# Second attention of a two-layer tower: the choice of experts is issued behind the new group's unit instead of behind the rotation

### What is the reference?

```python
# second attention, per sequence; q, k, v, g from x
Qc = running_sums(g * q, hist)
mean_s = 0.5 * (Qc.mean(-1) + k.mean(-1))
std_s = 0.5 * (std(Qc, ddof=1) + std(k, ddof=1))
Qn, Kn = (Qc - mean_s) / (std_s + 1e-6), (k - mean_s) / (std_s + 1e-6)
Qg, Kg = wedge(rope(Qn)), wedge(rope(Kn))
attn = where(causal, Qg @ Kg.T * dh ** -0.5, -inf)
probs = softmax(concat([attn, sink]))
h = h + probs[..., :t] @ v + probs[..., t:] * v_null

# experts
logits = layernorm(h) @ router_w.T + router_b
topk_p, topk_i = top_k(softmax(logits), 2)
gates = sum(one_hot(topk_i) * topk_p)
h = h + sum_e gates[:, e] * (gelu(xn @ w1[e].T + b1[e]) @ w2[e].T + b2[e])
```

### What does the change do?

In each round from t = 4 on, VectorE's `choose(t - 4)` stood behind `rotate(t - 1)`. It now stands behind `units(t)`, ahead of `kind_gate` and `maxima(t - 1)`. In rounds 8 to 11, which have no new group, it thereby stands behind `result(t - 2)` where there is one. No instruction is added or removed, and the other engines' programs are the same.

```diff
                     for t in range(1, NG + 4):
                         if 1 <= t <= NG:
                             rotate(t - 1)
-                        if 4 <= t <= NG + 3:
-                            if t == 4:
-                                dve.wait_ge(s_ids, 16)
-                            choose(t - 4)
                         if t < NG:
                             row_spread(t)
                             moments(t)
...
                             result(t - 2)
                         if t < NG:
                             units(t)
+                        if 4 <= t <= NG + 3:
+                            if t == 4:
+                                dve.wait_ge(s_ids, 16)
+                            choose(t - 4)
                         if t in GATE_AT:
                             kind_gate(GATE_AT[t])
```

### What does the profiler show before the change?

One profiled execution on the slowest core, in us unless ns is written; L12 is line 12 of the kernel. 1 busy time (PEld: TensorE's weight loads), 2 busy tenths in 40 slices (PEclk: granted clock), 3 DMA queues, 4 the chain that ended last, 5 costly groups with the idle time before them and its releaser, 6 DMA issues. The chain is left out here.

```text
span 684.9 us, 14081 instructions
## 1 busy us (share of the span) xinstructions
PE 488.8 (71%) x3870; PEld 401.6 (59%) x3871; DVE 406.0 (59%) x1593; ACT 359.7 (53%) x1001; POOL 272.8 (40%) x449
## 2 busy tenths in 40 slices
PE   4768884746756676687878786600799999999940
PEld 1746673325644346566666675500389999999940
DVE  5745545476989879865677877732433433443316
ACT  4153341887589886457765555400066556655510
POOL 2032351344433244242312657775024544554440
PEclk9577898778887658999999997655799999999985
DMA  8500000000000000014000001112577777777219
GB/s 246 141 1 2 2 2 3 0 1 0 1 1 1 0 1 1 1 33 215 1 0 9 29 29 48 44 56 79 135 191 204 215 203 204 208 192 198 84 50 318
DMA packets 44145, 53.97 MB, mean 79 GB/s; under 512 B 9951, under 2 KB 28644, under 8 KB 43837
## 3 DMA queue, kind: packets, MB, share of 16 engines
q1 hardware_dynamic: 38332, 44.28, 23.1%
q0 software_dynamic: 4608, 8.54, 3.6%
q10 hardware_dynamic: 1152, 0.54, 0.3%
HBM read 41.56 MB, written 12.81 MB: 79 GB/s over the span
## 5 line engine op out<-in xcount | busy, mean ns | idle before, releaser
L1995 POOL DMA_INDIRECT ys_rows<-yo,dest x80 | 78.7, 983 | 103.3 <-POOLq L1992 90.5
L2075 ACT ACTIVATE hid<-acc,w1b 128x128 f32<-128x128 f32 x320 | 87.1, 385 | 55.0 <-ACTq L2072 54.9
L2127 PE MATMUL acc<-w_all,hid 128*128 x640 | 85.1, 281 | 1.9 <-PEq L2124 0.8
L2127 PEld LDWEIGHTS acc<-w_all,hid 128*128 128x128 f32 x640 | 77.5, 191 | 6.2 <-issue 4.1
L2116 PE MATMUL acc<-xT,w1b 128*128 128x128 f32 x640 | 78.5, 276 | 1.8 <-PEq L2112 1.7
L1337 ACT ACTIVATE signs<-act,neg_t 128x512 bf16<-128x512 f32 (+1 forms) x108 | 68.9, 640 | 18.6 <-POOL neg_t L1232 12.4
L2116 PEld LDWEIGHTS acc<-xT,w1b 128*128 128x128 f32 x640 | 74.6, 192 | 2.9 <-issue 2.8
L716 POOL DMA_INDIRECT xs_rows<-xr,posi x64 | 63.6, 994 | 23.9 <-issue 18.0
L1950 DVE COPY xT<-acc 128x256 f32<-128x256 f32 x40 | 17.0, 425 | 64.7 <-DVEq L1949 63.2
L148 POOL TENSOR_TENSOR rstd<-mv,cst 128x3 f32<-128x3 f32 x8 | 7.0, 869 | 89.9 <-POOLq L147 87.5
L1613 PE MATMUL acc<-ident,kept 128*128 128x128 f32 x120 | 21.2, 340 | 25.1 <-DVEq L974 15.5
(11 more groups left out here) (321 smaller groups left out, 1221.3 us busy)
## 6 DMA issues: line engine op xcount, KB each, us to landing
w1b<-in_w1b SPq DMA_DIRECT2D x80, 258.0 KB
xg<-xs_rows SPq DMA_DIRECT2D x80, 66.0 KB
w_all<-in_w SPq DMA_DIRECT2D x1, 4096.0 KB, 13.4
w_all<-ys_rows SPq DMA_DIRECT2D x16, 256.0 KB, 5.8
code_r<-in_ids SPq DMA_DIRECT2D x1, 2048.0 KB, 8.2
out<-h SPq DMA_DIRECT2D x16, 128.0 KB, 3.6
ys_rows<-yo,dest POOLq DMA_INDIRECT x80
xs_rows<-xr,posi POOLq DMA_INDIRECT x64, 2.4
```

What stands on the lines that cost most here:

```text
L1995: nc.gpsimd.indirect_dma_start(ys_dram[:, :], bass.IndirectOffsetOnAxis(dest[:, m, n:n + 1], 0), yo[:, m, n, :], None, bounds_check=TOPK * ...
L2075: m = nc.scalar.activation(hid[:, at, c, :], acc[:, at, c * P:(c + 1) * P], ACT.Gelu, bias=w1b[:, n, FF + c:FF + c + 1])
L2127: t = nc.tensor.matmul(acc[:, at, 0:P], hid[:, at, c, :], w2_all[:, bass.ds(row // REGION, 1), c, :].rearrange("p a c -> p (a c)"), start= ...
```

### What were the times without the change?

| | |
|---|---|
| median of 3 runs | 689.66 us (682.61 to 691.04) |
| the profiled execution's own time | 687.21 us, span 684.9 us |
| PE busy | 488.8 us (71%) |
| DVE busy | 406.0 us (59%) |
| ACT busy | 359.7 us (53%) |
| POOL busy | 272.8 us (40%) |
| rounds 1 to 11 of the second attention | about 296 to 452 us of the span |

### Faster or slower?

Faster: a run takes 0.64% less time than it did.

With the choice behind the unit the kernel took 680.76 us (median of 13 runs, 679.21 to 687.86), against 688.03 us for the kernel before (13 runs, 682.61 to 691.04). The ratio is 0.9936, 95% interval 0.9909 to 0.9963, which is 4.4 us (0.0064 x 688.03). The medians lie 7.3 us apart, but single runs of each kernel spread over more than 8 us, so the ratio is the better measure of the effect.

A forecast was written before the change was run, and what follows sets the result against it. No engine is full where the change acts; GpSimd's string of scatters sets the end. -3.0 (round 7) - 0.5 (round 8) + 0.2 (rounds 4 to 6) = -3.3 us from 689.66, so 686.4 us, within 681.0 to 690.5 us.

The forecast's parts named there:

- Round 7, forecast 3.0 us: Round 7: with the choice behind the unit, moments, deviation and all scatters start 3.0 us sooner; counted as -3.0 us.
- the chain through the moments: Round 7: the choice runs ahead of VectorE's moments, for which GpSimd's deviation of group 7 waited 5.83 us.
- the step by which earlier moments alone bring the scatters and the next rotation forward: Round 7: scatters start 3.0 us sooner; the choice fills VectorE's 2.93 us power wait, next rotation about 3 us sooner.
- GpSimd's string of scatters sets the end: From round 7's deviation to the last group's scatters: experts load behind them, so what moves this string moves the end.
- 0.5 us for a wait in it that goes: Round 8: the result no longer stands behind a choice, GpSimd's 1.21 us wait goes; 0.5 us of it counted.
- the wait that I expected in its place in round 9: Round 9: the result waits for TensorE anyway and GpSimd will then wait for it; hence only 0.5 of 1.21 us.
- Rounds 4 to 6, forecast 0.2 us lost: Rounds 4 to 6: TensorE sets the pace; choice delays round 5's maxima up to 2.3 us, mostly hidden; +0.2 us altogether.
- the forecast's other side: Rounds 4 to 6: maxima 1 to 2.3 us late each, followers too; costs about 5 us against 3.5, 691 us; no chance given.
- Behind the scatters, forecast nothing: After the last group's scatters: the experts load their rows there; the sum has no term for this stretch.

### Why the forecast came near the size, and was wrong on part of the way

**The cause.** The change made the kernel 0.64% faster (ratio 0.9936, 0.9909 to 0.9963; 4.4 us), against a forecast of 3.3 us. The main cause is round 7, which became 2.96 us shorter because VectorE no longer waits in it; rounds 4 to 6 give the rest. In the old place the choice of experts, 3.0 us of small VectorE instructions, stood ahead of two things that other engines wait for, and what they make of them comes back to VectorE in the same round. One is the moments of the new group: GpSimd starts its deviation, four scatters and then the power of an older group behind them, and the power was ready 2.93 us after VectorE asked for it. The other is the unit: ScalarE normalises behind it and copies the transposed rows only then, so logits and ranks are late too. In round 7 of the kernel before, the power and the ranks ended within 0.02 us of each other (415.92 and 415.94 us). The timelines of GpSimd and TensorE, kernel before:

```profile
414.88 1.04 POOL L1282 TENSOR_TENSOR rs<-mv,cst 128x4 f32<-128x4 f32 x1
```

```profile
415.70 0.24 PE L1786 MATMUL acc<-both,ones_h 128*128 128x16 bf16 x4
```

VectorE asked for the ranks at 416.43 us, so by an estimate from these rows an earlier power alone could have won some 0.5 us. Behind the unit, the choice fills the time in which both are made, and VectorE runs through round 7 without a wait: 14.25 us in place of 17.21, with busy time of 13.3 us in both.

**That both chains count is shown.** With the choice moved behind the moments but ahead of the unit the power was in time and the ranks came 2.79 us late: round 7 took 17.76 us, the kernel 1.0057 of before. (Most of that loss lies in rounds 4 to 6, 58.55 us in place of 56.12, where the same wait stands twice, 2.38 and 2.41 us.) With ScalarE's copy taken out from behind the unit as well, all three waits went, round 7 took 14.27 us and the kernel 0.9931. With the copy taken out and the choice left in its old place, round 7 took 17.23 us and the kernel 0.9995.

**Round 7, forecast 3.0 us.** The size is right: 2.96 us, and 2.95 us with this round alone changed, which by itself gave 0.9966 (0.9938 to 0.9994). That the way was complete is not, and the size owes something to luck. The forecast named only the chain through the moments. Its number holds because the full change frees both; a reader who had put the choice behind the moments on its word would have got a slower kernel. So the step by which earlier moments alone bring the scatters and the next rotation forward was half of the reason.

**GpSimd's string of scatters sets the end.** The forecast took the row of powers and scatters that GpSimd works off from round 7 on to set when the experts can load, and counted 0.5 us for a wait in it that goes. Right as far as it goes. From round 7's deviation on GpSimd now paused only at the change of blocks (5.56 us in both kernels), and its wait of 1.21 us for round 8's mean and variance went. The stretch behind round 8's rotation gave 1.07 us (52.65 to 51.58): the wait that I expected in its place in round 9 didn't come. That GpSimd's string ran far enough behind VectorE for this is the likely reason, not one that was tested. In a kernel with the late rounds alone changed it did come, 1.05 us of it, and the ratio was 0.9997.

**Rounds 4 to 6, forecast 0.2 us lost.** This is the step that was wrong. The forecast had TensorE set the pace there and the choice only delay the maxima. The three rounds fell from 56.12 to 53.69 us. Part of that is TensorE's clock in the profiled run: other kernels with the old order there took 55.27 and 57.86 us, while two with the new order agreed to 0.02 us, so in these profiles the new order is 1.6 us or more shorter. With the old order and ScalarE's copy moved they took 53.41 us, so the sum of the rounds is no clean measure of VectorE's order, and with rounds 4 to 6 alone changed the ratio, 0.9980 (0.9954 to 1.0007), leaves room for no effect at all.

The rows show two things that the forecast left out. It read the idle time ahead of the maxima in round 5 alone, 0.66 us; ahead of those of rounds 4 and 6 VectorE stood idle for 2.19 and 2.66 us, and the choice now fills that time. Only round 6's wait repeats in other kernels with the old order (2.75 to 2.90 us); round 4's was 0.74 to 0.75 us there. The maxima of round 5 did come 1.9 us later, counted from the round's start, and that round was 1.29 us longer, as the forecast's other side had it, but this isn't carried on; an old-order kernel also took 21.30 us for it, so the order is not shown to be the reason. The other thing is a pause of TensorE in round 6. It used to run out of work 2.43 us before GpSimd's spread, and now comes to it just in time. In the old order two groups of eight matmuls behind the pause took 3.80 us together, the first of them at a granted clock of 0.50, the lower of the two levels (1.2 of 2.4 GHz); in the new one the clock was 1.00, and they took 2.20 us. All eight profiles agree: 3.80 to 3.99 us in the four with the choice ahead of the moments in that round, 2.20 us in the four others. The Trainium skill, "TensorE: Matmul & The Clock Gate", section "HAM oscillation — how this bites in real kernels", describes matmuls behind a gap that start at the half clock. The trace agrees in part: the first 14 matmuls behind the pause still ran at 1.00, and the low clock came with the next group, at 2.08 us in place of 1.16; in the kernel with rounds 8 to 11 alone changed it came with the first, at 1.96 us in place of 1.28. I had counted late instructions, and neither the waits nor the pause that they would close.

**Behind the scatters, forecast nothing.** The profiled run gave 2.2 us back: from the last group's first scatter to the first scatter of an expert's result it took 35.84 us in place of 34.18, at a granted clock of 0.69 in place of 0.75, and 0.49 us in the rest. The experiments don't tie this to the order: four kernels with the choice in different places took 33.87 to 34.53 us, two took 35.85 and 36.06, and one of these two had the choice where it was before. Whether it belongs to the change stays open.

**Luck in the size.** In the profiles the change shortened the stage up to the last group's scatters by 6.5 us, twice the forecast of 3.3 us: 3.0 us of it in round 7, 2.4 us in rounds 4 to 6 and 1.1 us behind them. The 2.2 us given back behind the scatters make 4.3 us of it, close to the ratio's 4.4 us. So the total came near the forecast because a gain that it didn't see and a loss that it didn't see partly cancel. The forecast of 686.4 us also started from a median of three runs, 689.66 us; from there the ratio gives 685.2 us, while the median of the thirteen runs, 680.76 us, lies just below the stated range of 681.0 to 690.5 us.

**What sets an order on engines like these.** The Trainium skill, "Perfetto Trace Analysis", section "Tensor Engine Instruction (MATMUL, LD_WEIGHTS)", calls the queues of VectorE, ScalarE and GpSimd strictly first in, first out. The trace agrees: with the choice behind the moments but ahead of the unit, ScalarE's copy of the transposed rows, whose transposes had ended about 410.6 us, began at 416.46 us behind a normalising that had waited for the unit.

### What carries over to other kernels?

In a software pipeline look, for each instruction that releases another engine, at what that engine has queued behind it: a release held by work that nobody waits for comes back as a wait under the name of something else (here the unit came back as ranks). Issue what others wait for first, and put work with a late consumer where its engine would wait for the answers. Where a wait in the profile is about to be removed, check which other input of the same stretch ends next; here it ended 0.02 us later, and freeing the power alone, by a choice behind the moments and ahead of the unit, made the kernel slower (1.0057).

### What was not expected of the hardware?

TensorE's granted clock turned a small change of order into time. A pause of 2.43 us was followed, 14 matmuls later, by two groups of eight matmuls at 2.08 and 1.72 us that take 1.16 and 1.04 us at the full clock. And two profiles of the same instructions in rounds 4 to 7 differed by 1.75 us (73.33 and 75.08): rounds 5 and 6 by 2.75 us and round 4 by 1.01 us the other way, each longer where its granted clock was lower, while round 7 repeated to 0.01 us.
